# A DLRM tower on one core: GpSimd's pauses left out, slots and dense units placed anew

## The edit

The pauses and their buffer and semaphore go. In `ORDER` a cross step of the first row moves ahead of a turned one, and in the last row the two slots "f33" and "s33" change places. Of the units, "l3" of all but the last such unit moves by two steps, the first and last transposes by one each, and two units of `LAST_STEP` by one. Nine pairs of steps instead of eight are halved (0 and 7 are new, 8 goes), 13 instead of 11 in the last pair of tiles. A share for slot 29 and a lag of the last burst are changed too.

```diff
-LAST_SUM_LAG = 4
-ORDER = ("f00 f00 t01 s00 t01 s00 c01 c01 c01 t01 c01 t01 f11 s11 t02 f11",
+LAST_SUM_LAG = 6
+ORDER = ("f00 f00 t01 s00 t01 s00 c01 c01 c01 c01 t01 t01 f11 s11 t02 f11",
          "t02 s11 c12 t12 c12 t12 c02 c02 c02 t12 c02 t02 t12 c12 t02 c12",
          "f22 t23 f22 t23 s22 s22 c03 c03 t13 c03 t23 c03 t23 t13 c13 c13",
-         "c03 t13 c03 t13 t23 c03 t23 c03 c13 c13 t23 f33 t23 s33 s33 f33")
+         "c03 t13 c03 t13 t23 c03 t23 c03 c13 c13 t23 s33 t23 s33 f33 f33")
-PAUSE_AFTER = 4
-HALVED_SHARE = {15: 7, 26: 7, 31: 8, 19: 5, 28: 7, 11: 5}
-HALVED = (1, 3, 5, 8, 10, 13, 15, 18)
+HALVED_SHARE = {15: 7, 26: 7, 31: 8, 19: 5, 28: 7, 11: 5, 29: 5}
+HALVED = (0, 1, 3, 5, 7, 10, 13, 15, 18)
-HALVED_LAST = (1, 2, 5, 6, 7, 9, 10, 12, 15, 16, 17)
+HALVED_LAST = (0, 1, 2, 3, 5, 6, 7, 9, 10, 12, 15, 16, 17)
-TR_STEP = (-14, -10, -6, -3, 6, 8, 24, 26)
+TR_STEP = (-13, -10, -6, -3, 6, 8, 24, 27)
-MLP_STEP = {('l1', 0): 76, ('l1', 1): 81, ('l1', 2): 86, ('l1', 3): 95, ('l2', 0): 99, ('l2', 1): 107, ('l3', 0): 110}
-LAST_STEP = {('l1', 0): 76, ('l1', 1): 80, ('l1', 2): 86, ('l1', 3): 95, ('l2', 0): 101, ('l2', 1): 108, ('l3', 0): 111}
+MLP_STEP = {('l1', 0): 76, ('l1', 1): 81, ('l1', 2): 86, ('l1', 3): 95, ('l2', 0): 99, ('l2', 1): 107, ('l3', 0): 112}
+LAST_STEP = {('l1', 0): 76, ('l1', 1): 81, ('l1', 2): 86, ('l1', 3): 95, ('l2', 0): 101, ('l2', 1): 108, ('l3', 0): 110}
...
             for f in range(GF):
                 gather(0, 0, 0, f)
-                if f % PAUSE_AFTER == PAUSE_AFTER - 1:
-                    keep_apart(f // PAUSE_AFTER)
...
-            for n, (g, b, f) in enumerate(first, GF):
+            for g, b, f in first:
                 gather(0, g, b, f)
-                if n % PAUSE_AFTER == PAUSE_AFTER - 1:
-                    keep_apart(n // PAUSE_AFTER)
```

More of the change, by code:

```diff
@@ L276, in dlrm_tower @@
         y = sb("y", [1, 2, 2 * P], F32)
-        pause = sb("pause", [P, BANK], F32)
         T = ctx.enter_context(nc.psum_tensor("T", [P, T_RING, 2 * BANK], F32))
@@ L295, in dlrm_tower @@
         ones_1 = sem("ones_1")
-        paused = sem("paused")
         bank_full = sem("bank_full")
@@ L401, in halve @@
                 nc.gpsimd.tensor_tensor(p[:, :, :, 0:D // 2], p[:, :, :, 0:D // 2], p[:, :, :, D // 2:D], ALU.add).then_inc(half_done, 1)
[L403 to L407, removed]
             nc.gpsimd.memset(ident[:, :], 0.0).then_inc(ident_0, 1)
```

## The program it belongs to

```python
p = emb_inputs[:, ROW_IDX]; q = emb_inputs[:, COL_IDX]          # 496 pairs of fields
z = jnp.einsum('bne,hne,bnh->bn', p, kernel, q)                 # kernel: 64 x 496 x 64
h = jnp.concatenate([z, dense_ctx], axis=1)                     # 496 + 16 = 512
h = jnp.maximum(h @ W_top1 + b_top1, 0.0)                       # 512 -> 512
h = jnp.maximum(h @ W_top2 + b_top2, 0.0)                       # 512 -> 256
y = h @ W_top3                                                  # 256 -> 1
```

## The kernel as it stood

| | |
|---|---|
| median of 3 runs | 807.44 us (807.36 to 808.29) |
| profiled execution | 808.23 us, its span 806.4 us |
| TensorE matmuls | 751.5 us busy (93% of the span), 5352 instructions |
| VectorE | 701.8 us (87%), 680 |
| ScalarE | 709.3 us (88%), 5517 |
| GpSimd | 560.4 us (69%), 593 |
| mean granted clock of TensorE | 0.989 |

### Its profile

The page is one execution under the profiler, slowest core; times in us unless marked ns, Lnnn a source line. Parts: engine busy times, 40 slices in busy tenths (PEclk is TensorE's granted clock), DMA queues, the critical chain, the costliest instruction groups (busy, mean ns, idle before and its releaser), DMA issues.

```text
span 806.4 us, 18469 instructions
## 1 busy us (share of the span) xinstructions
PE 751.5 (93%) x5352; PEld 443.1 (55%) x5352; DVE 701.8 (87%) x680; ACT 709.3 (88%) x5517; POOL 560.4 (69%) x593
## 2 busy tenths in 40 slices
PE   1678888899999999999999999999999999999998
PEld 1443535466565564666566565665556665655646
DVE  1369977798999989998999999999899989998994
ACT  0368788989999989999999989999899989999995
POOL 7788777777777777777777777787778777771110
PEclk9989999999999999999999999999999999999999
DMA  1546311111111111111111110111011101110000
GB/s 34 146 135 192 109 27 27 27 26 24 26 25 25 24 24 24 26 24 24 25 24 25 25 25 22 27 25 24 22 24 26 26 22 24 25 26 0 2 1 0
DMA packets 33142, 28.09 MB, mean 35 GB/s; under 512 B 19721, under 2 KB 20753, under 8 KB 33041
## 3 DMA queue, kind: packets, MB, share of 16 engines
q0 software_dynamic: 16384, 16.81, 9.3%
q1 hardware_dynamic: 16656, 10.11, 4.5%
HBM read 26.87 MB, written 0.01 MB: 33 GB/s over the span
## 4 chain that ended last, share of the span: by engine, by line
PE 81%; POOL 6%; issue 5%; DVE 5%; ACT 2%; DMA 1%; DVEq 0%; POOLq 0%
PE T L669 33%; PE T L657 20%; PE psE L618 11%; PE psZ L689 11%; POOL E_low L391 5%; PE psE L603 4%; DVE prod L540 1%; DVE prod_t L519 1%; ACT prod L469 1%; DVE z L565 1%; DVE prod L545 1%; PE T L705 1%; PE psZ L613 1%; DMA E_low<-tbl,idx 1%; POOL pause L407 0%
## 5 line engine op out<-in xcount | busy, mean ns | idle before, releaser
L469 ACT ACTIVATE prod<-prod 128x64 f32<-128x64 f32 x2688 | 642.8, 245 | 8.0 <-DVE prod L537 6.3
L469 ACT ACTIVATION_READ_ACCUMULATOR prod<-prod 128x1 f32 x2688 | 514.7, 191 | 0.0
L669 PE MATMUL T<-kst,eT 64*128 64x512 f32 (+3 forms) x2304 | 336.5, 418 | 12.2 <-ACT eT L444 4.4
L391 POOL DMA_INDIRECT E_low<-tbl,idx x256 | 242.1, 946 | 88.9 <-issue 56.1
L391 POOL DMA_INDIRECT E_high<-tbl,idx x256 | 242.0, 945 | 82.8 <-issue 57.4
L519 DVE TENSOR_TENSOR prod_t<-T,eT 128x1024 f32<-128x1024 f32 x192 | 233.3, 1218 | 27.1 <-PE T L657 27.0
L537 DVE TENSOR_TENSOR prod<-T,E_low 128x1024 f32<-128x1024 f32 x192 | 230.6, 1217 | 21.4 <-PE T L669 21.4
L669 PEld LDWEIGHTS T<-kst,eT 64*128 64x128 f32 x2304 | 179.7, 189 | 96.3 <-issue 54.7
L657 PE MATMUL T<-eT,kst 64*128 64x256 f32 x1536 | 211.1, 395 | 6.6 <-issue 4.1
L657 PEld LDWEIGHTS T<-eT,kst 64*128 64x128 f32 x1536 | 141.7, 189 | 92.4 <-issue 44.3
L565 DVE TENSOR_REDUCE z<-prod 128x12 f32<-128x768 f32 (+7 forms) x161 | 136.9, 876 | 0.0
(11 more groups left out here) (43 smaller groups left out, 213.3 us busy)
## 6 DMA issues: line engine op xcount, KB each, us to landing
kst<-K_T SPq DMA_DIRECT2D x28, 256.0 KB, 3.0
E_low<-tbl,idx POOLq DMA_INDIRECT x256, 2.4
E_high<-tbl,idx POOLq DMA_INDIRECT x256, 2.4
w<-W_top SPq DMA_DIRECT2D x1, 1024.0 KB
kst<-K_T SPq DMA_DIRECT2D x4, 192.0 KB, 2.8
w<-W_top SPq DMA_DIRECT2D x1, 512.0 KB
z<-dense_ctx SPq DMA_DIRECT2D x16, 8.0 KB
idx<-ids SPq DMA_DIRECT2D x1, 224.0 KB, 4.7
```

The source lines that it names most:

```text
L391: nc.gpsimd.indirect_dma_start(out=embeddings(t, b, g)[:, f % GF, :], out_offset=None, in_=tables[f], in_offset=bass.IndirectOffsetOnAxis( ...
L469: last = nc.scalar.activation(x, x, ACT.Copy, accum_out=z[:, b, Z_COLUMNS[s][m]:Z_COLUMNS[s][m] + 1])
L669: last = nc.tensor.matmul(T[:, s_ring(t, n), bank + m * D:bank + (m + w) * D], eT[rows, i // 2, b * P:(b + 1) * P], kst[rows, at + m * D:a ...
```

## On the chip

New time over old: 0.9875, so faster.

The changed kernel takes **797.56 us** (median of four runs, 797.41 to 797.64), the kernel before 807.48 beside it: a ratio of 0.9875, with a 95% interval of 0.9858 to 0.9892. The forecast was 796.7 in 794.0 to 801.0. The span of the profiled execution fell from 806.4 to 795.8 us.

A forecast was written before the change was run, and what follows sets the result against it. GpSimd's gather stream was taken to bound the start up to 151 us, then TensorE's order with all engines nearly full. Start -6.3, additions and swap -0.6, units -3.8: -10.7 us, giving 796.7 us, range 794.0 to 801.0.

The forecast's parts named there:

- the three crossings: Repeating pairs: "l3", transposes 0 and 7 set beside bursts save TensorE 0.18, 0.19 and 0.19 us a pair.
- the swap: End of a pair's order: exchanging "f33" and "s33" makes VectorE 0.23 us later at z.
- the wait ahead of step 6: Steady pairs: TensorE's 0.32 us wait for VectorE goes, as the reduction moved from step 2 is halved.
- What it put at nothing in the last pair: Last pair of tiles: two more halved pairs, run on a GpSimd without gathers, delay nobody for long; no effect counted.
- I let 1.05 of the 1.15 be absorbed: Pair 1: GpSimd's new addition delays a reduction 1.15 us, later waits absorb 1.05; start -6.3 us, or -5.2 with nothing absorbed.
- 0.8 us for the profiled execution's own time: Base of the sum: the profiled execution, 808.23 us, was 0.8 above the median, so 797.5 became 796.7.
- 2.8 + 1.1 + 2.3: Start: TensorE comes 2.8 us earlier at 47.28 and loses waits of 1.10 and 2.33 us, together 6.2 us.
- A: First pair: ScalarE becomes the bound, 2.4 us of step 9's columns stay on TensorE's path; about 799, chance 0.15.
- B: Pairs: VectorE takes over and hides the crossings, 3.8 us becomes about 1; 799.5 to 800, chance 0.10.
- C: Every pair: GpSimd becomes the bound, the new addition delaying a reduction 1.15 us in seven pairs; about 803.5, chance 0.07.
- D: First 64 gathers: without pauses an unbroken row runs slower, at 1.5 us each about 812; chance 0.05.
- E: Whole kernel: nothing visible, 806 to 809, if an unfound wait holds both start and pairs; chance 0.03.

The follow-up runs named there:

- run 2: Kernel before with only the dense units and transposes at the change's places: 803.40 us, a pair 91.96 us.
- run 3: Kernel before with only the change's two lists of halved pairs of steps: 806.06 us, a pair 92.13 us.
- run 4: Kernel before with only the change's two edits of the order of slots: 809.83 us, a pair 92.79 us.
- run 11: Changed kernel with last-burst lag, slot 29's share, t = 6's last dense unit and the last pair's halved list as before: 798.44 us.
- run 5: Changed kernel with steps 0 and 1 not halved in pair 1 alone: 796.38 us.
- run 6: Changed kernel with the last row of the order as before (f33 ahead of s33): 795.64 us.
- run 8: Changed kernel with the last order row as before and steps 0 and 1 not halved in pair 1: 794.42 us.
- run 1: Kernel before with only its 16 pauses left out: 800.86 us.
- run 12: Kernel before with a pause after every second gather, 32 instead of 16: 814.07 us.
- run 7: Changed kernel with the first row of the order as before (cross step behind the turned one): 797.27 us.
- run 10: Changed kernel with the whole order as before and steps 0, 1, 3 and 5 not halved in pair 1: 794.65 us.

## Afterwards

### Why the prediction was right, and the step that failed

**The pairs, term by term.** The periods of runs 2 to 4 against 92.53 give the units -0.57, the additions -0.39 and the order +0.27. Their sum is -0.69, and the whole change made a pair 0.69 us shorter. The prediction had 0.57 for the three crossings, 0.23 for the swap and 0.32 for the wait ahead of step 6: each is right, the last two a little small. What it put at nothing in the last pair is worth 0.39 us there (run 11), which the six pairs of the sum already hold. Each wait was read from its own rows, and in this stretch the next thing to be late is far enough away.

**The start.** The step that failed is "I let 1.05 of the 1.15 be absorbed". Runs 2, 3, 5, 6 and 8 show that the new addition costs pair 1 about its price: step 18 is 0.74 us earlier without it in run 5 and 1.25 between runs 6 and 8, and run 3, whose products ran as fast as those of run 2, has step 18 1.19 us behind it. The waits of VectorE for TensorE that were to absorb it do not, because TensorE, in turn, waits for VectorE (1.21 us at 150.06). The correct term is the prediction's own other end, -5.2. The pauses alone are as forecast, 6.4 us by the medians. With 1.15 where 0.1 stood the forecast is 796.7 + 1.05 = 797.75; 797.56 was measured. The mechanism was known to the prediction; the size that it chose between its two ends was wrong.

**Why the spans seem to say otherwise.** By the spans the start gave 6.03 us, close to the forecast 6.3, but that is luck: two things offset each other. The profiled execution of before has the slow pair of products, 3.62 us. Runs 1 to 4 all have 1.99, so that each has this gain beside its own effect. Among themselves they can be compared as they are: by step 18 the pauses are worth 6.0 us (run 1 against runs 2 and 4) and the addition costs 1.15 to 1.19 (run 3 against runs 4 and 2). Against the kernel before, the slow pair has to be reckoned out. Taken alone the four parts move step 18 by -7.09, -1.07, +0.11 and -1.03, in sum -9.08; together they move it by -6.03. If the slow pair is worth x, the sum counts it four times and the whole once, so x = 3.05 / 3 = 1.02. This takes the parts to add up. It leaves the pauses -6.07, the units -0.05, the additions +1.13 and the order -0.01: the prediction's values but for the absorption. That x is one number for four runs, worked out and not measured by itself; the kernel before and run 3, whose programs agree up to there (run 3's first addition starts at 153.05 us) and whose waits are equal, show that the two products differ by the execution (3.62 and 1.99). The spans agree with it: most executions of the kernel before have 805.3 to 805.5 us, the profiled one 806.4. The prediction subtracted 0.8 us for the profiled execution's own time without asking what in the trace it was; it was most likely this, though no trace of a shorter execution was kept.

**The path to the gain was another.** "2.8 + 1.1 + 2.3" gave the right sum, but the 2.8 us at 47.28 did not last: 1.33 were left by step 32, and the rest came back at the later landings. Run 11 shows that this does not matter: 2.5 us in pair 0 are 0.01 at step 18. Up to there GpSimd decides (run 12 adds 6.8 us to its stream, and the kernel takes 6.5 longer), and what TensorE gains or loses on the way is waiting time.

**The rivals.** The late evacuation of A happened in full and cost at most some 0.3 us at the end: TensorE had made the transposes of stack 8 at 52.23 (51.79 + 0.44), ScalarE, in its timeline of the changed kernel, evacuated them at 54.67, TensorE waited 2.91 us, and run 7, without it, ends 0.3 us earlier.

```profile
54.67 0.37 ACT L431 ACTIVATE eT<-psE 128x256 f32<-128x256 f32 x1
```

The sign that I named for A was therefore no sign of its price. B is out by run 2. C holds in pair 1 alone. The rule behind it (the Trainium skill, GPSIMD Engine Reference, section 4.1, Engine selection: elementwise work to VectorE) agrees with pair 1, where the addition costs 0.7 to 1.25 us. It does not agree with the pairs after it, where the new list saves 0.39 us each (run 3): there GpSimd ends this addition 2.2 us or more ahead of its reduction in that run, 2.7 in the changed kernel. D is out: the 108 steps of gathers from 6.77 us on, among the loads of slices too, take 1.253 us each. E is out by the time.

**What showed it.** Of the signs that were named for right, the gathers' pace, the gather at 142.15, the wait at 151.29, the units beside bursts and the 0.69 us a pair are there. VectorE waits for the addition in pair 1 alone, but for that of steps 3 and 5 too (0.96 us). Of the signs for wrong one is there, the late evacuation of stack 8.

### What to carry to other kernels

A gain in the stretch that one queue bounds is read at the point where that queue lets go (here step 18 of pair 1), not on the way there. Work moved to an engine with spare time is a gain only where that engine is not itself late: give such a list of moved work a version of its own for the start, as run 8 does. When the profiled execution is longer than the median, look for the stretch that makes it so before the sum is made, and don't carry the difference to the new kernel as a constant.

### What was not expected of the hardware

Two programs that are the same up to there, with the same wait of 2.33 us for the same landing, ran the two products behind it in 3.62 us in one execution, at a granted clock of 0.50 (1.2 GHz), and in 1.99 in the other (the kernel before and run 3). The window of run 3, with its columns as in run 10 above:

```profile
151.60:153.60 2.00, 2.00 (x10) 0.76 (x10) 0.00 (x0) 1.89 (x13) 1.67 (x3) 1.00 0.08 16
```

The runs that waited 0.26 to 1.49 us there all show 1.99, and run 10, with 2.41 us, shows 2.98. (The Trainium skill, TensorE: Matmul & The Clock Gate, Part 1: The HAM clock gate, says that the number of slow matmuls at a kernel's start differs from run to run. No run here shows that of the start; the traces show the like in the middle of a kernel.)

Pair 0 differs by 2.5 us at step 32 between two executions of programs that agree up to the last pair (83.01 in the changed kernel, 80.48 in run 11), without a trace of it 80 us later.
